# Two attention stages of one kernel: other orders of the queues, a later wait for the context loads, a first tile written out

## The chip, the cores and the metric

The kernel runs on one core of a Trainium2 chip (trn2), as one program. The metric is the time of one execution on the device in microseconds (us). A core has five engines with a queue of instructions each: PE (TensorE, matrix products and transposes), DVE (VectorE), ACT (ScalarE), POOL (GpSimd, also the gathers by index) and SP (SyncE, here the plain DMA transfers). Queues run in order, and wait for each other by semaphores.

## The reference

4096 tokens of width 256 go through four residual steps, x = x + tanh(gate) * f(layernorm(x)):

- attention 0: queries from x, keys and values from a context of 64 tokens per sequence and from x itself, RMS norm, rotary positions (`cos` and `sin` of position times frequency), softmax, 16 heads of 128, output product;
- experts 0: the best two of 8 experts per token;
- attention 1: queries from x, keys and values from the same context, 16 heads of 16, scores clipped to +-50 and masked, softmax, output product, then a layer norm of the result with gain and shift;
- experts 1: the best two of 12 experts per token, with a bound on the tokens of each.

Inputs and output are float32; many products are taken as three half-precision products (high x high, high x low, low x high).

## The kernel before

The tokens lie in 32 tiles of 128 (two sequences each). The four steps run one after the other, each in its own block; x stays on the chip in `X`.

**Attention 0** (`attention0`). `WeightSplit` loads float32 weights in pieces of 1024 columns through 5 slots; ACT makes the high half (`high_only`), DVE the low half (`low_scaled`). The pieces of the first loads are `wk` (1), `wq` (4), `wv` (1) and `wo` (4); six more belong to the later steps and are converted at the end. `RopeTables` makes sine and cosine in four parts of 8 tiles (16 entries per partition): DVE reduces the angles (`reduce`, seven dependent instructions), ACT takes the sines (`sines`), SP stores the part to a table in main memory (`store`), from which each tile reads its rows (`raw`). One set of buffers serves all parts, so a part is reduced only when the sines of the part before are made, and the sines write only when that part is stored. POOL multiplies the raw rows with the norm weights (`tables`), DVE rotates (`rotate`), POOL adds and roots.

Each engine's list for one step of the pipeline is `iteration(t, p, c)`: projections of tile t, softmax of tile p, output of tile c, so three tiles are in work. Tile 0 alone is `iteration(0, None, None)`; before it ACT and DVE convert all six pieces of `wk`, `wq`, `wv`, after it the four of `wo` and the remaining rope parts, then `iteration(1, 0, None)` and the loop follow. SP issues: positions, frequencies, five pieces, nine constants, then `load(0)`, which in its middle waits for the first rope part to be stored, and after it the sixth piece. PE waits for all six low halves before tile 0, POOL and PE for the nine constants.

**Attention 1** (`attention1`). Per tile: `fetch` and `gather` bring the two expert rows, `add_row` adds them to x, statistics and `root_x` give the scale, `standard_x` the normalised x; PE transposes it (`turn_x`), ACT and DVE make its high and low half (`high_x`, `low_x`); `query_key` makes queries and keys, ACT keeps them, `value` makes the values in the same PSUM bank; `scores`, `cap` (clip and mask), `exponentials`, `weigh` (two halves), `normalize`, `turn_context`, `result`; then layer norm of the result (`moments_d`, `center`, `root_d`, `add_delta`), the norm for the experts (`moments_y`, `root_y`, `standard_y`), `turn_y`, `high_y`, `low_y` and `route` with `keep_logits`. `add_beta` on POOL adds the shift to x in between. Transposes of x and y and the routing use one PSUM bank, `turn`. The context tile `cT` has two buffers, filled by SP (`load_context`, L1615).

`walk` runs `iteration(g, odd)`: in step n, `g[l]` is tile n - l, or None where there is none. An engine's list with its lags is the order of its queue; a larger lag means that the operation is written in a later step. The first and last steps are unrolled, the rest is a loop of two steps.

Of the kernel before, what the change touches and what calls it, by code (L numbers as in the profile page):

```python
# [13 lines left out]
P = 128  # L14
# [33 lines left out]
class RopeTables:  # L48


    TILES = 8

    def __init__(self, nc, stack, NT, rope_dram):
# [3 lines left out]
        self.parts = [slice(k, min(2 * NT, k + n)) for k in range(0, 2 * NT, n)]  # L57
# [66 lines left out]
class WeightSplit:  # L124


    PIECE, SLOTS = 1024, 5

    def __init__(self, nc, stack, tag, jobs):
# [46 lines left out]
def attention0(nc, NT, a, rope_dram, context_dram, wq, wk, wv, wo, weights, later, constants, const_done, ident, X, y1, logits):  # L176
# [21 lines left out]
    with ExitStack() as ctx:  # L198
# [104 lines left out]
        split = WeightSplit(nc, ctx, "split_a", weights + later)  # L303
        QKV, ALL, LATER = 6, 10, len(split.pieces)
        FIRST = split.SLOTS
# [4 lines left out]
        def _(sp):  # L310
            rope.load(sp, a["pos"], a["freq"])
            split.load(sp, 0, FIRST)
            sp.dma_start(ident[:, :], a["ident"]).then_inc(const_in, 16)
            for dst, src in ((router[:, :, :], gate_dram.rearrange("p (c e) -> p c e", c=DC)),
                             (gate[:, :], g_xattn.partition_broadcast(P)),
                             (qw[:, 0, :], qnw.partition_broadcast(P)), (kw[:, 0, :], knw.partition_broadcast(P)),
                             (qw[:, 1, 0:HALF], qnw[HALF:].partition_broadcast(P)),
                             (qw[:, 1, HALF:], qnw[0:HALF].partition_broadcast(P)),
                             (kw[:, 1, 0:HALF], knw[HALF:].partition_broadcast(P)),
                             (kw[:, 1, HALF:], knw[0:HALF].partition_broadcast(P))):  # L320
                sp.dma_start(dst, src).then_inc(const_in, 16)
            for s in (x_in, ctx_in, raw_in, xres_in, y1_out):
                sp.sem_inc(s, 16)
# [8 lines left out]
            def load(t, first=False):  # L332
# [33 lines left out]
            split.load(sp, FIRST, ALL)  # L366
# [3 lines left out]
            for k in range(1, len(rope.parts)):  # L370
                rope.store(sp, k)
# [21 lines left out]
        def _(pool):  # L393
# [101 lines left out]
            iteration(0, None, None)  # L495
# [7 lines left out]
        def _(pe):  # L503
# [207 lines left out]

            pe.wait_ge(split.low_made, QKV)
            iteration(0, None, None)
# [10 lines left out]
        def _(dve):  # L724
# [173 lines left out]
        def _(act):  # L898
# [184 lines left out]
def route0(nc, NT, J, logits, consts, dest, weight, expert, index, weights, ident):  # L1083
# [5 lines left out]
    with ExitStack() as ctx:  # L1089
# [29 lines left out]
        split = WeightSplit(nc, ctx, "split_b", weights)  # L1119
# [415 lines left out]
def attention1(nc, NT, k1, consts, X, sorted0, context_dram, dest, weight, wq, wk, wv, router, ident, tgates, logits,  # L1535
# [3 lines left out]
    LAGS = 6  # L1539
    STRIDE = STRIP + 2  # L1540
    with ExitStack() as ctx:
# [39 lines left out]
        v_const, a_const, s_turn, a_turn, v_turn, p_const, p_turn = map(sem, (  # L1581
            "v_const", "a_const", "s_turn", "a_turn", "v_turn", "p_const", "p_turn"))
# [11 lines left out]
        p_rx, p_rd, p_ry, p_beta = map(sem, ("p_rx", "p_rd", "p_ry", "p_beta"))  # L1594
        block = ctx.enter_context(nc.Block())
# [17 lines left out]
        def _(sp):  # L1613

            def load_context(t, odd):  # L1615

                if not (isinstance(t, int) and t < 2):
                    sp.wait_ge(e_v, last(1, t - 1, 1))
                    sp.sem_inc(s_turn, 1)
# [12 lines left out]
        def _(pool):  # L1632
# [14 lines left out]
            def move(n, s, t):  # L1647

                pool.wait_ge(s, last(3, t, 2))
                pool.sem_inc(p_turn, 1)  # L1650
# [3 lines left out]
            def gather(t):  # L1654
# [4 lines left out]
                pool.sem_inc(p_turn, 1)  # L1659
# [9 lines left out]
            def root_d(t):  # L1669
# [5 lines left out]
                pool.sem_inc(p_turn, 1)  # L1675
# [741 lines left out]
```

## Time and profile before

| | |
|---|---|
| timed runs | 1904.89, 1910.22, 1911.36 us (median 1910.22) |
| profiled execution | 1907.64 us, span 1905.9 us |
| mean granted TensorE clock | 0.972 of full speed |
| PE busy | 1706.8 us (90%) |
| DVE busy | 1269.5 us (67%) |
| ACT busy | 1071.3 us (56%) |
| POOL busy | 884.9 us (46%) |
| attention 0, start to first instruction of the next step | 0 to 1002 us |
| attention 1, first to last instruction | 1478 to 1789 us |

A line of a timeline has the start in us from the first instruction, the duration, engine, line of the kernel, operation, output<-inputs, a count where several are merged, and in brackets how long the engine stood idle before it and what ended that. Matmuls overlap: the distance between starts is the cost of one, the duration has its tail in it. SPq is the issue of a transfer, not the transfer.

### The profile page before, as it was taken

To read this page: it belongs to the slowest core of one execution; us is meant where nothing else is said; L and a number is where in the kernel's file an instruction comes from. 1 tells how busy PE (TensorE), PEld (TensorE's weight loads), DVE (VectorE), ACT (ScalarE), POOL (GpSimd) and SP (SyncE) were. 2 spreads that over 40 slices of the span, in tenths; PEclk is the share of its full clock that TensorE was granted. 3 is DMA by queue.
4 is the path that set the end of the run, shared out by engine and by line. 5 is a ranking of instruction groups with operands and counts; after the bars stand their busy time and mean duration, and the time that the engine had idled before them with its cause. 6 is when DMAs were issued, how large, how long until landed. Compare 5 with 4: busy or idle time off the path is not lost. (4 is left out here: it accounts for less than half of the span.)

```text
span 1905.9 us, 47496 instructions
## 1 busy us (share of the span) xinstructions
PE 1706.8 (90%) x13766; PEld 1245.7 (65%) x13767; DVE 1269.5 (67%) x2695; ACT 1071.3 (56%) x3154; POOL 884.9 (46%) x1239
## 2 busy tenths in 40 slices
PE   2199999999999999999978789989997699999799
PEld 1167777777777777777764455555554577777567
DVE  5577787787787778778765344444443588888666
ACT  3377777777777777677766422222222355555343
POOL 2176776776776776677630011111111455655100
PEclk9699999999999999999998899999999699999899
DMA  5110110111011011011106311111111111111001
GB/s 169 55 42 22 34 36 25 28 36 28 25 36 32 21 36 34 20 36 36 45 22 203 93 50 49 50 50 48 51 50 39 43 48 44 44 47 41 4 31 59
DMA packets 108717, 88.67 MB, mean 47 GB/s; under 512 B 48129, under 2 KB 99074, under 8 KB 108674
## 3 DMA queue, kind: packets, MB, share of 16 engines
q1 hardware_dynamic: 102146, 70.27, 12.6%
q0 software_dynamic: 6528, 17.83, 3.4%
q8 instruction: 26, 0.43, 0.1%
q14 instruction: 17, 0.14, 0.0%
HBM read 61.84 MB, written 26.21 MB: 46 GB/s over the span
## 5 line engine op out<-in xcount | busy, mean ns | idle before, releaser
L1319 POOL DMA_INDIRECT e_rows<-y,e_now x72 | 68.0, 944 | 395.3 <-DVE e_now L1454 395.0
L962 ACT ACTIVATE score<-score,nb,rqT 128x128 f32<-128x128 f32 x512 | 224.4, 448 | 1.3 <-DVE nb L788 1.3
L434 POOL TENSOR_TENSOR q<-q 128x512 f32<-128x512 f32 x128 | 159.1, 1274 | 20.0 <-DVE q L766 20.0
L1433 ACT ACTIVATE e_iThi<-e_turn_i 128x512 f16<-128x512 f32 x72 | 43.0, 597 | 217.8 <-PE e_turn_i L1378 217.8
L805 DVE TENSOR_TENSOR attnT_lo<-outp,attnT_hi 128x512 f16<-128x512 f32 x128 | 87.8, 686 | 104.7 <-ACT attnT_hi L976 104.7
L1463 DVE TENSOR_TENSOR e_iTlo<-e_turn_i,e_iThi 128x512 f16<-128x512 f32 x72 | 49.8, 692 | 158.5 <-ACT e_iThi L1433 158.5
L636 PE MATMUL outp<-wo_hi,attnT_hi 128*128 128x256 f16 x512 | 139.9, 273 | 1.4 <-DVE attnT_lo L805 1.4
L636 PE MATMUL outp<-wo_hi,attnT_lo 128*128 128x256 f16 x512 | 139.6, 273 | 0.0
L636 PE MATMUL outp<-wo_lo,attnT_hi 128*128 128x256 f16 x512 | 139.6, 273 | 0.0
L626 PE MATMUL outp<-PT,v 128*128 128x256 f32 x512 | 131.9, 380 | 3.8 <-DVE attnT_lo L805 3.8
L603 PE MATMUL score<-kT,qT 128*128 128x128 f32 x1024 | 135.2, 275 | 0.0
L603 PEld LDWEIGHTS score<-kT,qT 128*128 128x128 f32 x1024 | 126.9, 192 | 1.7
L1354 PE MATMUL e_up<-e_w_hi,e_xThi 128*128 x288 | 110.3, 383 | 16.0 <-issue 13.6
L962 ACT ACTIVATION_READ_ACCUMULATOR score<-score,nb,rqT 128x1 f32 x512 | 114.3, 223 | 0.0
L927 ACT ACTIVATE proj<-proj 128x128 f32<-128x128 f32 x256 | 69.1, 270 | 78.6 <-DVE k L766 74.9
L1354 PE MATMUL e_up<-e_w_lo,e_xThi 128*128 x288 | 110.0, 382 | 0.0
L1354 PE MATMUL e_up<-e_w_hi,e_xTlo 128*128 x288 | 109.9, 382 | 0.0
L460 POOL TENSOR_TENSOR rq<-rq,half_neg 128x8 f32<-128x8 f32 x64 | 105.1, 1641 | 5.0
L434 POOL TENSOR_TENSOR k<-k 128x512 f32<-128x512 f32 x64 | 84.4, 1319 | 45.0 <-DVE k L766 45.0
L626 PEld LDWEIGHTS outp<-PT,v 128*128 128x128 f32 x512 | 89.8, 191 | 15.3 <-ACT PT L970 2.9
L521 PE MATMUL proj<-wq_hi,kv_hi 128*128 128x512 f16 x256 | 96.9, 378 | 0.8 <-ACT sq L933 0.8
L521 PE MATMUL proj<-wq_hi,kv_lo 128*128 128x512 f16 x256 | 97.0, 379 | 0.0
(329 smaller groups left out, 5367.1 us busy)
## 6 DMA issues: line engine op xcount, KB each, us to landing
sorted<-e_result SPq DMA_DIRECT2D x72, 128.0 KB, 1.7
split_b_stage<-in_e_w SPq DMA_DIRECT2D x16, 512.0 KB, 4.1
raw<-rope_tables SPq DMA_DIRECT2D x192, 32.0 KB, 2.0
xt<-in_x SPq DMA_DIRECT2D x32, 128.0 KB, 2.3
ctx<-in_ctxT SPq DMA_DIRECT2D x32, 128.0 KB, 2.2
rope_tables<-table SPq DMA_DIRECT2D x4, 1024.0 KB, 4.4
xres<-in_x SPq DMA_DIRECT2D x32, 128.0 KB, 2.1
y<-yn SPq DMA_DIRECT2D x32, 128.0 KB, 1.7
```

The lines of the kernel that those rows point to most:

```text
L434: pool.tensor_tensor(y, y, z, ALU.add).then_inc(po_add, 1)
L460: pool.tensor_tensor(rq[:, part], rq[:, part], half_neg[:, part], ALU.pow).then_inc(po_r, 1)
L521: i = pe.matmul(out, left(c, a), right(c, b), start=(n == 0), stop=(n == len(steps) - 1))
L603: i = pe.matmul(score[w % 2][:, m * P:(m + 1) * P], qT[:, b, h:h + 2, :], kT[:, b, h // GROUP, :], start=True, stop=True)
L626: i = pe.matmul(outp[:, k * 256:(k + 1) * 256], v[:, b, g * HD0:(g + 1) * HD0], PT[:, w % 2, 2 * k:2 * k + 2, :], start=True, stop=True)
L636: i = pe.matmul(outp[:, 0:D], attnT[a][:, h, :, :], wo[b][:, h * D:(h + 1) * D], start=(h == 0 and a == b), stop=(h == H0 - 1 and a == 1))
L805: dve.tensor_tensor(attnT[1][:, part, w // 2, :], outp[:, :].rearrange("p (h s) -> p h s", h=2 * GROUP), attnT[0][:, part, w // 2, :], ALU ...
L927: i = act.activation(y, y, ACT.Square, accum_out=ssk[:, n * KV0 + h:n * KV0 + h + 1])
L962: i = act.activation(part, part, ACT.Exp, bias=nb[:, w % 2, m:m + 1], scale=rqT[:, w // 2, pair:pair + 1], accum_out=es[:, w % 2, m:m + 1])
L1319: pool.indirect_dma_start(rows[:, k, :], None, y1, bass.IndirectOffsetOnAxis(ap=now[:, k:k + 1], axis=0)).then_inc(rows_in[k], 16)
L1354: i = pe.matmul(bank[:, 0:width], left[a][:, k, c * P:(c + 1) * P], right[b][:, bass.ds(e * (chunks * width) + c * width, width)], start=( ...
L1463: dve.tensor_tensor(iT[1][:, 1 - k, :], turn_i[1 - k][:, :], iT[0][:, 1 - k, :], ALU.subtract).then_inc(dv_i, 1)
```

## The change

The rope table is made in five parts, the first of two tiles. `WeightSplit` gets six slots here. SP loads one weight piece, x and context first, then the constants and five pieces; tile 0 is written out on each engine, with conversions and the second rope part between its operations. In attention 1 the context load of tile t waits for `value(t-2)` in place of `value(t-1)`, all four queues get another order and larger lags, and y is standardised by ACT with a scale and a shift that POOL makes. (Counting semaphores that only separate waits are merged into one, `step`.)

```diff
@@ RopeTables
-    TILES = 8
+    FIRST, TILES = 2, 8
-        self.parts = [slice(k, min(2 * NT, k + n)) for k in range(0, 2 * NT, n)]
+        edges = [0, *range(2 * self.FIRST, 2 * NT, n), 2 * NT]
+        self.parts = [slice(*part) for part in zip(edges, edges[1:])]
@@ attention0
-        split = WeightSplit(nc, ctx, "split_a", weights + later)
-        QKV, ALL, LATER = 6, 10, len(split.pieces)
+        split = WeightSplit(nc, ctx, "split_a", weights + later, 6)
+        K, QK, QKV, ALL = 1, 5, 6, 10
@@ sync
-            split.load(sp, 0, FIRST)
+            split.load(sp, 0, K)
             sp.dma_start(ident[:, :], a["ident"]).then_inc(const_in, 16)
-            for dst, src in ((router[:, :, :], gate_dram.rearrange("p (c e) -> p c e", c=DC)),
...
-                sp.dma_start(dst, src).then_inc(const_in, 16)
...
                 if first:
+                    load_constants()
+                    split.load(sp, K, QKV)
                     rope.store(sp, 0)
...
             load(0, first=True)
             load_res(0)
-            split.load(sp, FIRST, ALL)
+            split.load(sp, QKV, ALL)
+            rope.store(sp, 1)
             for tile, src in constants:
                 sp.dma_start(tile[:, :], src).then_inc(const_done, 16)
             load(1)
-            for k in range(1, len(rope.parts)):
+            for k in range(2, len(rope.parts)):
                 rope.store(sp, k)
...
-            split.load(sp, ALL, ALL + FIRST)
+            split.load(sp, ALL)
...
-                if c == NT - 1:
-                    split.load(sp, ALL + FIRST)
@@ gpsimd (tile 0; the rest of it as in iteration)
-            iteration(0, None, None)
+            root_x(0)
+            low_context(0)
+            tables(0)
+            add(0, "k0")
...
@@ tensor (tile 0)
+            x_turn(0)
+            pe.wait_ge(split.low_made, K)
+            project(0, "k0")
+            project(0, "k1")
+            pe.wait_ge(split.low_made, QK)
+            project(0, "q2")
...
+            turn(0, "tk0")
             pe.wait_ge(split.low_made, QKV)
-            iteration(0, None, None)
+            project(0, "v1")
...
@@ vector (tile 0)
             rope.reduce(dve, 0)
-            split.low_scaled(dve, 0, QKV)
-            iteration(0, None, None)
+            split.low_scaled(dve, 0, K)
+            statistics(0)
+            standard_x(0)
+            split.low_scaled(dve, K, 2)
+            low_x(0)
+            split.low_scaled(dve, 2, 3)
+            rope.reduce(dve, 1)
+            split.low_scaled(dve, 3, QKV)
+            rotate(0, "k0")
...
+            sum_squares(0, 1)
+            sum_squares(0, 0)
             split.low_scaled(dve, QKV, ALL)
-            for k in range(1, len(rope.parts)):
+            for k in range(2, len(rope.parts)):
                 rope.reduce(dve, k)
@@ scalar (tile 0)
-            split.high_only(act, 0, 2)
+            split.high_only(act, 0, K)
             rope.sines(act, 0)
+            high_context(0)
+            split.high_only(act, K, 2)
+            high_x(0)
             split.high_only(act, 2, QKV)
-            iteration(0, None, None)
-            split.high_only(act, QKV, ALL)
-            for k in range(1, len(rope.parts)):
+            rope.sines(act, 1)
+            squares(0, "k0")
...
+            split.high_only(act, QKV, ALL - 2)
+            turned(0, "tk0")
...
+            values(0, 0)
+            values(0, 1)
+            split.high_only(act, ALL - 2, ALL)
+            moved_rq(0)
+            for k in range(2, len(rope.parts)):
                 rope.sines(act, k)
@@ attention1
-    LAGS = 6
+    LAGS = 10
@@ sync: load_context
-                    sp.wait_ge(e_v, last(1, t - 1, 1))
+                    sp.wait_ge(e_v, last(1, t - 2, 1))
@@ gpsimd
             def root_y(t):
                 pool.wait_ge(v_sty, last(2, t, 2))
-                power(2, p_ry, t, 2)
+                if not (isinstance(t, int) and t == 0):
+                    pool.wait_ge(a_sy, last(1, t - 1, 1))
+                power(2, p_ry, t, 3)
+                move(2, p_ry, t)
@@ scalar
+            def standard_y(t):
+                act.wait_ge(p_ry, last(3, t, 3))
+                if not (isinstance(t, int) and t == 0):
+                    act.wait_ge(e_y, last(1, t - 1, 1))
+                act.activation(yn[:, :], row(t), ACT.Identity, bias=shift[:, 2:3], scale=rstd[:, 2:3]).then_inc(a_sy, 1)
```

The vector engine's `standard_y` is taken out, its `moments_*` are cut into `stats_*` and `mean_*`, and `normalize` into `reciprocals` and `normalize`. The new order of each queue in attention 1, with the lag of the tile in brackets:

```
before
POOL root_d[4] root_x[1] gather[0] root_y[4] add_beta[1]
PE   weigh0[3] weigh1[3] route[5] scores[2] turn_x[1] turn_context[3] value[2] result[3] turn_y[4] query_key[1]
DVE  center[4] fetch[0] low_y[5] add_delta[4] standard_x[1] normalize[3] keep_logits[5] moments_y[4] cap0[2] cap1[2]
     standard_y[4] low_x[1] add_row0[0] moments_d[3] add_row1[0] moments_x[0]
ACT  high_y[5] exponentials1[3] keep_query[2] keep_key[2] high_x[1] turned_context[3] keep_value[2] exponentials0[2]
after
POOL root_x[3] root_y[8] add_beta[4] gather[1] root_d[6]
PE   turn_y[9] turn_context[6] query_key[4] route[9] result[6] weigh0[5] turn_x[3] weigh1[5] value[4] scores[4]
DVE  low_y[8] cap1[4] add_delta[6] standard_x[2] add_row0[1] fetch[0] keep_logits[8] add_row1[1] stats_d[5] stats_x[1]
     mean_d[5] stats_y[6] center[5] reciprocals[4] low_x[2] normalize[4] mean_y[6] mean_x[1] cap0[3]
ACT  high_y[8] turned_context[5] exponentials0[4] keep_query[3] exponentials1[4] keep_key[3] standard_y[7] high_x[2] keep_value[3]
```

## Rows read from the trace of the kernel before

**Rows 1.** Timeline of PE, attention 1: `scores` of the third and of the last tile (start, us, engine line operation).

```profile
1515.60 1.12 PE L1764 MATMUL a_score<-a_qT,a_kz 32*128 32x64 f32 x32 [0.38 <-issue]
...
1771.60 1.12 PE L1764 MATMUL a_score<-a_qT,a_kz 32*128 32x64 f32 x32
```

**Rows 2.** Windows: us, busy us of PE, PEld, DVE, ACT, POOL, then clock, DMA, GB/s.

```profile
1504.00:1508.00 4.00, 4.00 (x59) 3.55 (x60) 2.65 (x6) 1.01 (x3) 0.00 (x0) 0.50 0.01 5
1600.00:1700.00 100.00, 91.41 (x1477) 77.46 (x1477) 82.89 (x229) 59.18 (x160) 59.01 (x103) 1.00 0.15 43
```

**Rows 3.** Timeline of PE over one pass of attention 1.

```profile
1649.14 0.44 PE L1729 MATMUL a_turn<-ident,a_xn 128*128 128x128 f32 x2
1649.41 0.38 PE L1786 MATMUL a_fin<-ident,a_cx 128*128 128x128 f32 x2
1649.72 0.24 PE L1713 MATMUL a_proj<-a_wv_hi,a_cT 128*64 128x128 f16 x1
...
1650.65 0.69 PE L1791 MATMUL a_fin<-a_bo,a_row 1*128 1x256 f32 x2
...
1652.24 0.38 PE L1800 MATMUL a_turn<-ident,a_yn 128*128 128x128 f32 x2
1653.18 0.23 PE L1713 MATMUL a_proj<-a_xThi,a_wq_hi 128*128 128x128 f16 x1 [0.55 <-DMA a_cT<-context_parts]
...
1654.62 1.85 PE L1777 MATMUL a_outp<-a_vz,a_E 128*64 128x34 f32 x32
1656.40 0.18 PE L1807 MATMUL a_turn<-gate_hi,yThi 128*128 128x12 f16 x1
...
1656.93 1.12 PE L1764 MATMUL a_score<-a_qT,a_kz 32*128 32x64 f32 x32 [0.20 <-ACT a_kz L2014]
```

**Rows 4.** Waits in attention 1: engine, line, what for, total us, times, longest.

```profile
PE a_proj L1713 <- DMA a_cT<-context_parts: 14.9, 26, 0.7
```

**Rows 5.** Timeline of all engines, first 38 us.

```profile
8.05 0.97 SPq L321 DMA_DIRECT2D kw<-in_knw  x2
...
14.32 0.38 POOL L472 TENSOR_SCALAR qw<-qw 128x64 f32<-128x64 f32 x1 [13.40 <-DMA kw<-in_knw]
...
14.96 0.40 SPq L119 DMA_DIRECT2D rope_tables<-table  x1
...
19.42 0.56 SPq L350 DMA_DIRECT2D raw<-rope_tables  x1
...
23.84 0.43 SPq L148 DMA_DIRECT2D split_a_stage<-in_wv  x1
...
27.77 1.06 ACT L161 ACTIVATE wv_hi<-split_a_stage 128x1024 f16<-128x1024 f32 x1 [10.00 <-DMA split_a_stage<-in_wv]
...
37.60 0.69 DVE L765 TENSOR_TENSOR k<-proj,tab 128x512 f32<-128x512 f32 x1 [3.62 <-PE proj L521]
```

**Rows 6.** Timeline of DVE between tile 0 and tile 1 of attention 0.

```profile
57.52 4.63 DVE L167 SCALAR_TENSOR_TENSOR wo_lo<-split_a_stage,wo_hi 128x1024 f16<-128x1024 f32 x4 [8.61 <-ACT wo_hi L161]
62.07 1.22 DVE L95 TENSOR_TENSOR angle<-pos_f,freq 128x1024 f32<-128x1024 f32 x1
...
72.36 1.23 DVE L95 TENSOR_TENSOR angle<-pos_f,freq 128x1024 f32<-128x1024 f32 x1 [3.11 <-ACT table L114]
...
94.80 0.43 DVE L732 BATCH_NORM_STATS2 stats<-xt 128x6 f32<-128x256 f32 x1 [4.96 <-ACT tgate L1046]
```

**Rows 7.** Timeline of ACT, end of tile 0 of attention 0.

```profile
55.39 0.18 ACT L954 ACTIVATE rqT<-turnA 128x16 f32<-128x16 f32 x1 [2.53 <-PE turnA L588]
```

**Rows 8.** Groups of instructions in attention 1 (busy us in total, mean ns of one).

```profile
L1661 POOL DMA_INDIRECT a_rows<-sorted,a_now x64 | 64.8, 1013 | 27.6 <-issue 16.9 <-DVE a_now L1845 9.8 <-POOL a_vz L1639 0.8
...
L2014 ACT ACTIVATE a_kz<-a_proj,a_key_bias,a_key_scale 128x128 f32<-128x128 f32 x128 | 48.3, 470 | 0.0
...
L1927 DVE TENSOR_SCALAR a_yn<-X,a_mv,a_rstd 128x256 f32 (+1 forms) x32 | 20.3, 636 | 1.9 <-POOL a_rstd L1645 1.9
...
L1676 POOL TENSOR_SCALAR a_rstd<-a_mv,a_rs 128x1 f32<-128x1 f32 x32 | 12.6, 393 | 79.9 <-DVE a_mv L1901 79.9
```

More of the change, by code:

```diff
@@ L493, in iteration @@
                     root_q(t, 0)
-            iteration(0, None, None)
+            root_x(0)
+            low_context(0)
+            tables(0)
+            add(0, "k0")
+            root_k(0, 0)
+            scale_k(0, 0)
+            add(0, "k1")
+            root_k(0, 1)
+            add(0, "q0")
+            add(0, "q3")
+            add(0, "q2")
+            add(0, "q1")
+            scale_k(0, 1)
+            root_q(0, 1)
+            root_q(0, 0)
             iteration(1, 0, None)
@@ L1690, in iteration @@
             def iteration(g, odd):
+                if g[3] is not None:
+                    root_x(g[3])
+                if g[8] is not None:
+                    root_y(g[8])
                 if g[4] is not None:
-                    root_d(g[4])
+                    add_beta(g[4])
                 if g[1] is not None:
-                    root_x(g[1])
-                if g[0] is not None:
-                    gather(g[0])
-                if g[4] is not None:
-                    root_y(g[4])
-                if g[1] is not None:
-                    add_beta(g[1])
+                    gather(g[1])
+                if g[6] is not None:
+                    root_d(g[6])
             pool.wait_ge(p_const, 6)
@@ L1797, in turn_y @@
                 read_out(*users)
[L1798 removed]
+                pe.wait_ge(a_sy, last(1, t, 1))
                 for k in range(DC):
@@ L1811, in iteration @@
             def iteration(g, odd):
+                if g[9] is not None:
+                    turn_y(g[9], (v_xlo, g[4]), (v_ylo, g[10]), (v_log, g[10]))
+                if g[6] is not None:
+                    turn_context(g[6])
+                if g[4] is not None:
+                    query_key(g[4], (odd + 4) % 2)
+                if g[9] is not None:
+                    route(g[9], (v_ylo, g[9]), (v_log, g[10]), (v_xlo, g[4]))
+                if g[6] is not None:
+                    result(g[6])
+                if g[5] is not None:
+                    weigh(g[5], 0)
                 if g[3] is not None:
-                    weigh(g[3], 0)
-                    weigh(g[3], 1)
+                    turn_x(g[3], (v_log, g[9]), (v_ylo, g[9]), (v_xlo, g[4]))
                 if g[5] is not None:
-                    route(g[5], (v_ylo, g[5]), (v_log, g[6]), (v_xlo, g[2]))
-                if g[2] is not None:
-                    scores(g[2])
-                if g[1] is not None:
-                    turn_x(g[1], (v_log, g[5]), (v_xlo, g[2]), (v_ylo, g[5]))
-                if g[3] is not None:
-                    turn_context(g[3])
-                if g[2] is not None:
-                    value(g[2], (odd + 2) % 2)
-                if g[3] is not None:
-                    result(g[3])
+                    weigh(g[5], 1)
                 if g[4] is not None:
-                    turn_y(g[4], (v_xlo, g[1]), (v_log, g[5]), (v_ylo, g[5]))
-                if g[1] is not None:
-                    query_key(g[1], (odd + 1) % 2)
+                    value(g[4], (odd + 4) % 2)
+                    scores(g[4])
             walk(pe, iteration)
@@ L1940, in iteration @@
             def iteration(g, odd):
+                if g[8] is not None:
+                    low_y(g[8])
                 if g[4] is not None:
[L1942 removed]
+                    cap(g[4], 1)
+                if g[6] is not None:
+                    add_delta(g[6])
+                if g[2] is not None:
+                    standard_x(g[2])
+                if g[1] is not None:
+                    add_row(g[1], 0)
                 if g[0] is not None:
                     fetch(g[0])
+                if g[8] is not None:
+                    keep_logits(g[8])
+                if g[1] is not None:
+                    add_row(g[1], 1)
                 if g[5] is not None:
[L1946 to L1948 removed]
+                    stats_d(g[5])
+                if g[1] is not None:
+                    stats_x(g[1])
+                if g[5] is not None:
+                    mean_d(g[5])
+                if g[6] is not None:
+                    stats_y(g[6])
+                if g[5] is not None:
+                    center(g[5])
+                if g[4] is not None:
+                    reciprocals(g[4])
+                if g[2] is not None:
+                    low_x(g[2])
+                if g[4] is not None:
+                    normalize(g[4])
+                if g[6] is not None:
+                    mean_y(g[6])
                 if g[1] is not None:
[L1950 removed]
+                    mean_x(g[1])
                 if g[3] is not None:
[L1952 to L1970 removed]
+                    cap(g[3], 0)
             fetch(0, ahead=True)
```

150 lines of the change are left out of this document (80 added, 70 removed).

## The prediction

> **What bounds the kernel now.** I read the page's 40 slices and chain first, then the waits and the timelines of the two places that the diff touches: the start of attention 0 and the whole of attention 1. The page shows TensorE (PE) busy nearly everywhere, so elsewhere an edit on another engine pays nothing; the two places are where PE stands still or waits.
>
> In attention 1 each tile costs one pass of PE's list. From the third tile's `scores` to the last one's, 29 passes take 1771.60 - 1515.60 = 256.0 us, 8.83 us each [rows 1]. PE is busy for 91% of it, VectorE (DVE) for 83%, ScalarE (ACT) and GpSimd (POOL) for 59% [rows 2], so PE's list sets the pace. The reader should see one pass in its starts [rows 3]: `turn_x` 0.27, `turn_context` 0.31, `value` 0.93, `result` 1.59, `turn_y` at most 0.38, then an idle 0.55 until the context tile lands, `query_key` 1.44, both `weigh` 1.78, `route` 0.33, an idle 0.20 until ACT has written the keys, `scores` the remaining 1.04 (8.83 - 7.79). The 0.55 is no accident of this pass: 26 of the tiles wait so, 14.9 us together [rows 4]. Its cause is in the code: the load of tile t is issued only when `value(t-1)` is done, a `result` and a `turn_y` before `query_key(t)`.
>
> At the start of attention 0 the sixth weight piece is issued behind the first rope store and the raw loads, at 23.84, and lands at 27.77; tile 0's first rotation starts at 37.60 [rows 5]. Afterwards DVE waits 8.61 us for ACT to convert `wo`, then reduces three rope parts one after the other, 10.29 us each (72.36 - 62.07), and starts tile 1 at 94.80 [rows 6]. PE has nothing to do from about 55 [rows 7] to there.
>
> **The change in attention 1.** Edits that have one answer go together: the new order of the four queues, the later wait of the loads, and the deeper lags.
> Removed: the load of t now waits for `value(t-2)`, a whole pass earlier, so it lands passes before its use and the 0.55 goes. The key wait of 0.20 goes too: `value` and `scores` now stand last, behind `result`, `weigh(0)`, `turn_x`, `weigh(1)` (1.59 + 0.89 + 0.27 + 0.89) and `route`, nearly 4 us after `query_key`, in which ACT needs query 0.6, one exponential 0.6 and keys 1.5. What is left is 8.83 - 0.55 - 0.20 = 8.08 us by [rows 3]; 7.9 if the tails before the two waits overlap the next operation as other tails do. I take 8.0.
>
> Does another engine take PE's place? I lay one pass out from PE's `turn_y` at 0. `scores` of the pass before ends at 0.1; DVE caps to 0.9 while PE transposes and ACT makes the high part; `low_y` ends at 1.4, and `route` wants it at 2.1. `turn_context` gives ACT its input at 0.8; done at 1.5, wanted by `result` at 2.4. Exponentials end at 2.1 and 3.4, wanted at 4.0 and 5.1. Keys end at 4.9, wanted at 6.0. `weigh(1)` ends at 6.1; reciprocal, `low_x`, `normalize` are over at 7.1, wanted by the next `turn_context` at 8.3. `keep_value` ends at 7.9, wanted at 8.6. Every wait has at least 0.7 us to spare. DVE loses `standard_y` (L1927), 0.64 us [rows 8], and the waits between a statistics instruction and its aggregate, which are now filled: 6.2 us of issue in 8.0. ACT gains `standard_y`. It has no row there; bounds are the two-pointer activation of 128 columns, 0.47 [rows 8], and twice that; I take 0.58, as half of it is fixed. ACT's 59% of 8.83 is 5.2, with it 5.8. POOL gains a multiplication like L1676, 0.39 [rows 8]: 5.2 + 0.4, and with the gaps between its two gathers 6.6 of 8.0. Behind `root_y` on POOL are `add_beta` and the gather: the gather waits for DVE's rows in any case, until 3.9 in the pass, and its rows are used over 6 us later. SP has only the loads.
>
> Fill and drain. POOL now issues two more gathers (1.01 each [rows 8], with gaps 2.3) before the first `root_x`, so the first `turn_x` is some 1.7 us later; later passes make up for part, as the fourth one is already nearly full. For the third `scores` I take 2 us later; the bounds are 0 and 7, the latter if a whole pass of about 7 us of PE work, which has no `turn_y` and `route` yet, takes twice its time. PE runs this fill at half clock: 0.50 granted between 1504 and 1508 with PE busy all 4.00 us [rows 2]. The drain's chain (cap, exponential, weigh, normalise, result, centre, root, transpose, route) is the same; the shift and the hop to ACT add 0.5. The four more passes of the deeper pipeline hold no work of their own.
> A rule of the Trainium skill speaks against the deeper pipeline: "TensorE: Matmul & The Clock Gate", section "What's actually happening", says that the slow clock is the default and sustained activity releases it; a fill with PE work spread thinner would keep 1.2 GHz longer. As far as 0.50 in this fill goes the trace agrees; by the rule the third `scores` would be 7 us late instead of 2 and the sum 5 us worse.
> Sum: 29 x (8.83 - 8.0) - 2 - 0.5 = 21.6 us gained; bounds 29 x (8.83 - 8.3) - 7.5 = 8 and 29 x (8.83 - 7.85) = 28.
>
> **The change in attention 0.** SP's order: one weight piece, x and context, then eight constants (issued up to 8.05 + 0.97 now), the other five pieces, and only then the rope store. Before, the five first pieces and the constants behind them had landed by 14.32 [rows 5]; now the five pieces are issued from about 8 to 10 and land between 16.6 (1.8 us a piece) and 20.5 (the 12.7 us that five pieces and the constants took). The rope store is a quarter as large (two tiles for eight; 4.46 us from its issue to the first raw load before [rows 5]) and comes behind them; six raw loads at 0.63 and their landing follow, then POOL's six tables of 0.45: the tables are ready at about 26 to 33. DVE meanwhile: small reduction, pieces 1 to 3, the 16-entry part of 10.29 - 3.11 = 7.2 us, three more pieces at 1.16, and is free for the rotation at about 26. So DVE and tables come out nearly together; I take 27 for the rotation, 10.6 us before 37.60. PE's first two products are done by then, though at the slow clock.
> From the rotation to the end of `wo`'s low part the time was 62.07 - 37.60 = 24.5. POOL's additions in between stay. Of ACT's wait of 2.53 for `rq` [rows 7] about 0.95 goes, as the values no longer stand behind it, and two of four `wo` pieces (2 x 1.16 [rows 6]) are converted while ACT waits anyway: 3.3 us.
> Part 1's reduction and sines move beside tile 0, where ACT has room before the rotations. Three parts stay behind it, the last with 12 entries in place of 16: a quarter of 10.29, 2.5 us. The sixth slot lets the last weight piece of layer 1 be loaded early; its wait lay beside the last tile's out-projection and counts nothing, and if that cover were gone it would be a gain.
> Sum: 10.6 + 3.3 + 2.5 = 16.4 us; bounds 10 (tables at 33) and 18. The rest of attention 0 starts earlier and is as long as before.
>
> **Sum.** The profiled execution took 1907.64 us (span 1905.9), between the timed runs, 2.6 under their median of 1910.22. 1907.6 - 21.6 - 16.4 = 1869.6; I say 1870.
>
> **Rivals.**
> 1. Another engine becomes the bound in attention 1: DVE, whose caps wait for `scores` and whose statistics wait for `result`, loses more than its 1.8 us of room to POOL at the same time. For it: DVE is busy for 83% now [rows 2], and its own waits add to that. Against: `standard_y` leaves it, and its statistics no longer wait for themselves. At 8.45 us a tile the gain is 29 x 0.38 - 2.5 = 8.5, the time 1883.
> 2. The start is not sooner: constants, pieces and store interfere, and tables come at 37 as before. For it: constants behind five pieces landed 5 us after the last was issued. Then 5.8 of the 16.4 stay: 1880.
> 3. Slower: PE stalls at `route`. It now stands in the same pass as its own `turn_y`, with only 2.1 us of PE's other work between, and needs ACT's high and DVE's low part, the latter behind `cap`, which waits for `scores`. It decides once the stall passes 8.83 + (16.4 - 2.5)/29 - 8.0 = 1.3 us a tile, that is, once `low_y` ends later than 3.4 in the pass instead of 1.4; with DVE 2.7 late the stall is 2.0, and the time 1907.6 + 29 x 1.17 + 2.5 - 16.4 = 1928. For it: DVE is the second busiest engine. Against: its room of 1.8 us lies just ahead of `cap`.
> 4. The loads' wait goes but PE's idle time only moves, to `query_key` behind `keep_value` (0.7 us to spare): 8.83 stays, and with attention 0's gain 1907.6 + 2.5 - 16.4 = 1894.
>
> **How the numbers follow.** Forecast 0.78 (own range 1860 to 1880), rival 1 0.09, rival 2 0.06, rival 3 0.04, rival 4 0.03. All but rival 3 are faster by more than 0.3%, 5.7 us, about the least that can be told from no change here; I leave 0.02 for an end within it: faster 0.94, same 0.02, slower 0.04. The range takes in the bounds of both sums on the low side nearly in full (1907.6 - 46 = 1862, and 2 us of run spread) and rivals 1 and 2 on the high side: 1859 to 1889.
>
> **What would show it.** Right: no wait of PE for the context tile; `scores` to `scores` 7.9 to 8.1 us; 1771.60 - 1515.60 shrinks to about 232; first rotation near 27, first statistics of tile 1 near 78. Wrong in the first sum: a period over 8.3, with PE waiting at `route` for `low_y`, at `turn_context` for DVE, or at `query_key` for ACT; or third `scores` over 7 us later in the stage. Wrong in the second: a POOL table or a weight piece of tile 0 landing after 33, or DVE still waiting for `wo`.

## The result, and the profile after

The changed kernel takes 1882.71 us in the median (four runs, 1881.06 to 1885.03) against 1907.56 for the kernel before on the same chip: ratio 0.987, 95% interval 0.9844 to 0.9896. The profiled execution took 1881.06 us, span 1878.4 against 1905.9: 27.5 us less. 1870 was forecast: it is faster, but by two thirds of what was forecast.

Where the 27.5 us come from, by the first and last instructions of the stages in both traces (us):

| stretch | before | after | gain | forecast |
|---|---|---|---|---|
| start to first statistics of tile 1 | 94.80 | 85.93 | 8.87 | 16.4 |
| tile 1 to the last logits of attention 0 | 906.87 | 909.13 | -2.26 | 0 |
| from there to attention 1 | 476.68 | 476.21 | 0.47 | 0 |
| attention 1: first instruction to third `scores` | 37.25 | 35.42 | 1.83 | -2 |
| 29 passes | 256.00 | 235.53 | 20.47 | 24.1 |
| last `scores` to the last logits | 17.25 | 19.71 | -2.46 | -0.5 |

The 0.6 that are left lie behind attention 1. So attention 1 came out near the forecast, 19.8 us for 21.6, and attention 0 gave 6.6 of 16.4.

The period of attention 1 first, PE's timeline, third and last `scores`; they answer to [rows 1]:

```profile
1506.69 1.12 PE L1838 MATMUL a_score<-a_qT,a_kz 32*128 32x64 f32 x32
...
1742.22 1.12 PE L1838 MATMUL a_score<-a_qT,a_kz 32*128 32x64 f32 x32
```

That is 8.12 us a pass. The passes are not alike: the first are 7.6 (no `turn_y` and `route` yet), the last 7.9 and 7.2, and the full ones in the middle 8.25. The window of [rows 2] shows what holds the full ones (columns as there: busy us of PE, of PEld, which is PE's loading of weights, of DVE, ACT and POOL, then the granted clock):

```profile
1600.00:1700.00 100.00, 100.00 (x1568) 84.28 (x1567) 78.83 (x232) 67.78 (x184) 64.93 (x120) 1.00 0.16 47
```

PE never stands still, so both waits of [rows 3] are gone, and with them that of [rows 4]. What is left is PE's own list. One pass of it, to lay beside [rows 3]:

```profile
1637.87 0.44 PE L1874 MATMUL a_turn<-ident,a_yn 128*128 128x128 f32 x2
1638.14 0.38 PE L1860 MATMUL a_fin<-ident,a_cx 128*128 128x128 f32 x2
1638.36 0.22 PE L1787 MATMUL a_proj<-a_xThi,a_wq_hi 128*128 128x128 f16 x1
...
1639.77 0.18 PE L1881 MATMUL a_turn<-gate_hi,yThi 128*128 128x12 f16 x1
...
1640.27 0.69 PE L1865 MATMUL a_fin<-a_bo,a_row 1*128 1x256 f32 x2
...
1641.95 1.12 PE L1851 MATMUL a_outp<-a_vz,a_E 128*64 128x34 f32 x16
1643.00 0.44 PE L1803 MATMUL a_turn<-ident,a_xn 128*128 128x128 f32 x2
...
1645.09 1.12 PE L1838 MATMUL a_score<-a_qT,a_kz 32*128 32x64 f32 x32
```

From `weigh(0)` to the next `scores` at 1645.09 it takes 3.14 us for work that cost 1.78 + 0.27 + 0.93 = 2.98 in [rows 3]; `route` takes 0.50 for 0.33, `result` 1.68 for 1.59, while the two transposes ahead of `query_key` take 0.2 less. The idle times of the weight loads show a place (PEld, us in total, times, longest):

```profile
PEld a_outp L1851 <- issue: 14.8, 59, 0.3
```

Each of the two `weigh` has a lead of 0.25 us in which no weights are loaded. Whether that is what the pass pays for, experiments 7 and 8 ask.

The start of attention 0. SP issues the rope store at 11.39, the first raw load follows at 19.84, and the raw rows land at 25.1. Then POOL makes the six tables:

```profile
25.10 0.65 POOL L426 TENSOR_TENSOR tab<-raw,qw 128x128 f32<-128x128 f32 x1 [10.28 <-DMA raw<-rope_tables]
25.72 1.44 POOL L428 TENSOR_TENSOR tab<-raw,qw 128x128 f32<-128x128 f32 x1
...
28.51 1.43 POOL L428 TENSOR_TENSOR tab<-raw,kw 128x128 f32<-128x128 f32 x1
...
30.32 0.45 POOL L428 TENSOR_TENSOR tab<-raw,kw 128x128 f32<-128x128 f32 x1
```

Three take 1.43 or 1.44 where 0.45 was counted, just while DVE makes three low parts beside them. DVE from there to tile 1, which answers to the last rows of [rows 5, 6]:

```profile
25.36 2.88 DVE L169 SCALAR_TENSOR_TENSOR wq_lo<-split_a_stage,wq_hi 128x1024 f16<-128x1024 f32 x2
28.16 1.47 DVE L169 SCALAR_TENSOR_TENSOR wv_lo<-split_a_stage,wv_hi 128x1024 f16<-128x1024 f32 x1
30.86 0.69 DVE L803 TENSOR_TENSOR k<-proj,tab 128x512 f32<-128x512 f32 x1 [1.22 <-issue]
...
43.13 3.40 DVE L169 SCALAR_TENSOR_TENSOR wo_lo<-split_a_stage,wo_hi 128x1024 f16<-128x1024 f32 x2
53.04 2.36 DVE L169 SCALAR_TENSOR_TENSOR wo_lo<-split_a_stage,wo_hi 128x1024 f16<-128x1024 f32 x2 [6.50 <-ACT wo_hi L163]
55.31 1.22 DVE L96 TENSOR_TENSOR angle<-pos_f,freq 128x1024 f32<-128x1024 f32 x1
...
85.93 0.43 DVE L770 BATCH_NORM_STATS2 stats<-xt 128x6 f32<-128x256 f32 x1 [4.32 <-ACT tgate L1117]
```

The first rotation is 6.7 us earlier than before, the first reduction behind tile 0 also (62.07 to 55.31): nothing was gained in between. DVE still waits 6.50 us for ACT's second pair of `wo` pieces, which stands behind the values; why these came no sooner is told where the prediction's steps are gone through.

### The profile page after: what moved, and what is told of

It is laid out like the page before. It is cut to its first block and busy times, and to the rows that moved or that the text cites. A ratio compares the mean times of both kernels' runs of the same rounds, so it can differ in the third digit from the quotient of the medians.

```text
span 1878.4 us, 47603 instructions
## 1 busy us (share of the span) xinstructions
PE 1713.8 (91%) x13766; PEld 1249.0 (66%) x13767; DVE 1245.3 (66%) x2670; ACT 1082.9 (58%) x3189; POOL 896.7 (48%) x1271
## 3 DMA queue, kind: packets, MB, share of 16 engines
q1 hardware_dynamic: 102162, 70.27, 12.8%
## 5 line engine op out<-in xcount | busy, mean ns | idle before, releaser
L1732 POOL DMA_INDIRECT a_rows<-sorted,a_now x64 | 63.7, 995 | 76.3 <-DVE X L1926 65.7
```

What stands on the lines that cost most here:

```text
L1732: pool.indirect_dma_start(rows[:, k, :], None, sorted0, bass.IndirectOffsetOnAxis(ap=now[:, k:k + 1], axis=0)).then_inc(rows_in[k], 16)
```

## Experiments

Each ran in five rounds beside the kernel before; ratios are to that, with the 95% interval. The changed kernel stands at 0.987.

**1. Attention 1 alone** (the kernel before with the function `attention1` of the change).

> The kernel before with attention 1 alone taken from the change (attention 0 as before). Theory 1, the two parts add: the changed kernel's trace gives attention 1 293.0 us from its first VectorE instruction to the first of the last stage, against 313.4 before, so this run should gain 20.4: 1887, with the period of TensorE's pass at 8.1 and the first statistics of tile 1 at 94.8 as before. Rival, the parts are not additive because the clock granted in the fill of attention 1 depends on what ran before: a fill that is 2 us or more longer than 35.4 (first VectorE instruction to third scores), and 1890 or more.

Measured: 1891.43 us, ratio 0.992 (0.9907 to 0.9933). The period is 8.13, the first instruction to the third `scores` 35.5, the stage as long as in the changed kernel. Of the 4 us that are missing to 1887, 1.9 are in no edited place: in the profiled run attention 1 begins at 1480.26, 1.9 later than before, since tile 1 of attention 0 took 1.0 longer and its last out-projection, whose code is that of before, began at half clock (6.74 us for 5.14; DVE waited 1.57 us for it). The other 2 are the distance of that run, the fastest of the five (1889.47), to the median.

**2. The load's wait alone**, in the old order:

```diff
-                    sp.wait_ge(e_v, last(1, t - 1, 1))
+                    sp.wait_ge(e_v, last(1, t - 2, 1))
```

> The kernel before with one edit: the context load of tile t waits for value(t-2) in place of value(t-1). Theory 1: TensorE's list sets the pace and 26 waits of 0.55 to 0.57 us go, 14.9 us in all, the key wait of 0.20 stays: period 8.83 to 8.3, 1893. Rival: the idle time only moves, to route, scores or turn_y, because VectorE at 83% busy is close behind: period 8.6 to 8.83, 1901 to 1907, with new waits of TensorE for VectorE.

Measured: 1900.23 us, ratio 0.9961 (0.9946 to 0.9977): less than half of what theory 1 said. PE's waits from 1500 to 1770:

```profile
PE a_turn L1807 <- DVE yTlo L1932: 5.4, 12, 0.5
```

Beside two single waits of 0.6 and 0.4 that is all: the waits for context and keys are gone, and every second pass now waits 0.45 us at `route` for DVE's `low_y`: passes of 8.10 and 8.83 in turn. So the rival was half right, and rival 4 of the prediction has its place: in the old order VectorE is close behind. Two passes took 11.3 and 12.8 us, with PE at half clock in part of them while busy; at the mean of the others they would have taken 7 us less. The first of them (the third number from the end is the granted clock):

```profile
1545.00:1560.00 15.00, 14.86 (x186) 12.24 (x181) 10.42 (x29) 7.51 (x20) 7.68 (x14) 0.77 0.17 49
```

**3. The new order with the old wait** (in the changed kernel the diff above, the other way round).

> The changed kernel with the load of tile t again behind value(t-1). Theory 1: in the new order value ends 1.5 us before the next query_key, and a load takes 2.2 us from issue to landing, so TensorE stands 0.7 to 1.0 us in 30 passes: 1882 + 21 to 30 = 1903 to 1912, all of attention 1's gain lost. Rival: the new order alone carries the gain and the later wait only guards it: 1882 to 1886.

Measured: 1914.18 us, ratio 1.0037 (1.0025 to 1.005): a little slower than before, as theory 1 said and a little beyond its range. PE waits again:

```profile
PE a_proj L1787 <- DMA a_cT<-context_parts: 19.4, 22, 1.2
PE a_proj L1787 <- issue: 7.6, 7, 1.5
```

The passes take 9.0, and two of 13.8 and 10.8 lie in a stretch at half clock; at 9.0 they would have taken 6.6 us less, and the profiled run would be about level with the kernel before. With `value` at the end of the list there is less time to hide the load, not more. Experiments 2 and 3 together: neither the wait nor the order is worth 20 us alone; the order needs the wait, and the wait needs an order in which DVE is not next.

**4. y standardised by VectorE** (the instruction of before, L1927, put between `center` and `reciprocals`; `turn_y` and `root_y` wait for it instead of for ACT).

> The changed kernel with the standardisation of y back on VectorE (between its centring and its reciprocal), all orders else kept. Theory 1: TensorE's list is the bound with room elsewhere, VectorE goes from 79% to 85% busy, ScalarE from 68% to 60%, and the period stays at 8.1 to 8.2: 1880 to 1886. Rival: VectorE's 0.5 us more stands ahead of normalize, for which turn_context waits, and comes through in part: 0.3 to 0.5 us a pass, 1892 to 1897.

Measured: 1882.28 us (five runs of 1881.2 to 1883.9, one of 1901.1), ratio 0.9888 (0.9857 to 0.9918), as the changed kernel; period 8.12 to the hundredth. The window from 1600 to 1700:

```profile
1600.00:1700.00 100.00, 100.00 (x1573) 84.47 (x1572) 85.28 (x245) 61.50 (x169) 66.80 (x121) 1.00 0.15 47
```

DVE at 85% for 79% and PE still without a gap: moving y to ACT is worth nothing in the new order.

**5. Rope part 2 ahead of the last two `wo` pieces** on DVE:

```diff
-            split.low_scaled(dve, QKV, ALL)
-            for k in range(2, len(rope.parts)):
+            split.low_scaled(dve, QKV, ALL - 2)
+            rope.reduce(dve, 2)
+            split.low_scaled(dve, ALL - 2, ALL)
+            for k in range(3, len(rope.parts)):
```

> The changed kernel with VectorE's reduction of rope part 2 put ahead of its last two wo pieces, for which it waits 6.5 us for ScalarE. Theory 1: tile 1's start is set by the three reductions behind tile 0, pitch 10.3 us each; part 2 then starts at 46.6 in place of 55.3, its sines at 53.8, the two wo pieces (2.4 us) fall into the 3.1 us in which VectorE waits for the sines; tile 1's first statistics at 77 to 78 in place of 85.9, the run 8 us faster, 1874 to 1876. Rival: the start of tile 1 is held by something else that stands late (loads behind the rope store, ScalarE's table switch, TensorE's wait for the last wo piece): 85, and 1882.

Measured: 1871.68 us, ratio 0.9808 (0.9794 to 0.9822), 11 us better than the changed kernel.

```profile
46.30 1.22 DVE L96 TENSOR_TENSOR angle<-pos_f,freq 128x1024 f32<-128x1024 f32 x1
...
53.44 2.35 DVE L169 SCALAR_TENSOR_TENSOR wo_lo<-split_a_stage,wo_hi 128x1024 f16<-128x1024 f32 x2
56.63 1.23 DVE L96 TENSOR_TENSOR angle<-pos_f,freq 128x1024 f32<-128x1024 f32 x1 [0.84 <-ACT table L115]
...
76.96 0.43 DVE L770 BATCH_NORM_STATS2 stats<-xt 128x6 f32<-128x256 f32 x1 [4.32 <-ACT tgate L1119]
```

Tile 1 starts 8.97 earlier, with the first rotation where it was (30.80): 6.5 us are the wait for `wo`, and 2.4 the two low parts, which now lie in DVE's wait for the sines (0.84 left of 3.11). So the place of that wait in DVE's list set tile 1's start.

**6. No low parts beside the tables** (all six low parts ahead of part 1's reduction).

> The changed kernel with VectorE's low parts of all six first weight pieces ahead of the reduction of rope part 1, so that they no longer run beside GpSimd's six tables. Theory 1: the four tables at 1.43 us were held up by the low parts that VectorE made at the same time (2.88 and 1.47 us for three); without them the tables take 0.45 each, 25.1 to 28, and the first rotation follows the end of the reduction, near 28.7 in place of 30.9; 2 us less. Rival A: the reduction holds GpSimd up just as well, first rotation at 30 to 31. Rival B: 2 us here are not seen in the end, as they lie ahead of the wait for wo: tile 1's start is 85.9 and the time 1882.

Measured: 1882.0 us, ratio 0.9863 (0.9842 to 0.9884), no change. Rival A holds: the tables now run beside the reduction and are nearly as slow (1.43 twice, 0.90), the rotation is at 30.57, and tile 1 at 86.02. As the rotation hardly moved, rival B was not put to the test.

**7. and 8. Where `turn_x` stands** in PE's list: behind both `weigh`, and ahead of both.

> The changed kernel with turn_x behind both weigh, which then stand side by side as before. Theory 1: splitting them costs TensorE 0.15 to 0.3 us a pass (weigh 1.05 + 0.9 and turn_x 0.37, against 1.77 and 0.27 before), so the period falls from 8.26 to 8.0 to 8.1: 1875 to 1879. Rival: the pass costs the same, because the lead-in only moves to value behind turn_x: 8.26, 1882. Second rival: turn_x 0.9 us later makes VectorE's low part, and normalize behind it, late for turn_context: over 8.3, 1885 or more.

Measured: 1876.4 us, ratio 0.9839 (0.9822 to 0.9856), period 8.04.

> The changed kernel with turn_x ahead of both weigh instead of between them. Theory 1: as for the pair above, the period falls to 8.0 to 8.1, as the two weigh stand side by side: 1875 to 1879. Rival: turn_x then needs VectorE's keep_logits, over at the very moment at which result ends, so TensorE waits 0.1 to 0.3 us there and nothing is gained: 1882.

Measured: 1873.2 us, ratio 0.9817 (0.98 to 0.9834), period 7.87; full passes 8.04 in place of 8.26, the early ones 7.11 in place of 7.58. PEld's waits in 7, then in 8:

```profile
PEld a_outp L1851 <- issue: 10.0, 30, 0.3
PEld a_proj L1787 <- issue: 5.0, 30, 0.2
```

```profile
PEld a_turn L1803 <- issue: 9.2, 21, 0.5
PEld a_outp L1851 <- issue: 5.2, 30, 0.3
```

One lead is left for `weigh` instead of two. In 7, `value` behind `turn_x` has one of its own; in 8, `turn_x` has one in two thirds of the passes, put down to issue, and once (0.7) to DVE's logits; the early passes, which have no logits yet, save 0.47 instead of 0.22, so the rival is right in part. But in sum these leads are no shorter (14.8 us in the changed kernel, 15.0 in 7, 14.4 in 8), so they do not account for the gain. What the experiments show is that the place of `turn_x` is worth 0.09 to 0.25 us of the period. In a full pass the two `weigh`, `turn_x` and `value` take 3.14 in the changed kernel, 3.08 in 7 and 2.81 in 8 (where `result` takes 0.09 more); why, was not taken apart.

**9. Both edits that helped** (5 and 8 together).

> The changed kernel with both edits that helped: VectorE's rope part 2 ahead of its last two wo pieces, and turn_x ahead of both weigh. Theory 1: they act in stages that don't touch and add: 11.0 and 9.5 us under 1882.5, so 1862, with tile 1's first statistics at 77 and a period of 7.87. Rival: part of either gain was the luck of where TensorE's clock fell, and is not repeated: 1866 to 1872.

Measured: 1864.12 us, ratio 0.9768 (0.9755 to 0.9781), tile 1 at 77.55, period 7.87. The gains add, but for some 2 us; this beats the changed kernel by 1%.

**10. The gate's tanh early on ACT**, on top of 9.

> As best, and ScalarE computes the gate's tanh behind its first weight pieces, where it waits 5.3 us for VectorE, in place of behind the last sines. Theory 1: VectorE's wait of 4.32 us ahead of tile 1 falls away, ScalarE's 1.7 us for the table load and two small instructions too; tile 1's first statistics at 72 to 75 and 1.7 to 3 us off the end: 1859 to 1861. Rival: ScalarE loads its table for the exponentials all the same, at tile 1's start, on the path: statistics earlier, but tile 1's first rotation and the end the same, 1862.

Measured: 1862.98 us, ratio 0.9758 (0.9745 to 0.9771): not to be told from 9, though its last reduction ended 1.1 us later. VectorE's first statistics come at 74.30, but its first reciprocal at 80.33 (9: 80.90), as ScalarE then loads the table for the exponentials in their way:

```profile
77.14 1.28 ACT L1016 ACT_TABLE_LOAD   x1
78.44 0.43 ACT L1016 ACTIVATE score<-score,nb,rqT 128x128 f32<-128x128 f32 x1
```

**11. DVE still while POOL makes the tables**, on top of 9 (the low parts of pieces 4 to 6 behind the rotation of k).

> As best, and VectorE makes the low parts of weight pieces 4 to 6 behind the rotation of both halves of k, so that it does nothing while GpSimd makes tile 0's tables. Theory 1, VectorE's instructions on 1024 columns hold GpSimd's multiplications up: all six tables take 0.45 us, first rotation at 27.9 in place of 30.8; as the low parts (4.4 us) then stand ahead of q2, 0 to 1.5 us of it reaches tile 1. Rival: GpSimd's tables are slow for another reason (the raw loads that land at that time): 1.43 each again, rotation at 30.8, and the end is 2 us later than best.

Measured: 1865.86 us, ratio 0.9781 (0.9767 to 0.9794). POOL's six tables, to lay beside the lines above:

```profile
25.16 0.53 POOL L426 TENSOR_TENSOR tab<-raw,qw 128x128 f32<-128x128 f32 x1 [10.40 <-DMA raw<-rope_tables]
25.66 0.45 POOL L428 TENSOR_TENSOR tab<-raw,qw 128x128 f32<-128x128 f32 x1
...
27.31 0.46 POOL L428 TENSOR_TENSOR tab<-raw,kw 128x128 f32<-128x128 f32 x1
```

The raw rows landed at the same moment and the tables are at full pace: what slowed them was DVE. The first rotation is at 27.86 and the end is none the better. That does not show that the 3 us were off the path: the three low parts now stand behind that rotation, and the next one, of q2, comes at 35.55 (9: 33.21).

**12. Attention 0 alone** (the changed kernel with `attention1` of before).

> The changed kernel with attention 1 as before: attention 0's part alone. Theory 1, the parts add: 1882.5 - 1891.4 = 8.9 us gained, 1898; tile 1's first statistics at 85.9, period 8.83. Rival: attention 1's fill or period changes with the moment at which it starts: 1901 or more, or 1895 or less, with a period other than 8.83.

Measured: 1901.35 us, ratio 0.9965 (0.9951 to 0.9979). Tile 1 starts at 85.99 as in the changed kernel; the old attention 1 took 38.5 us to its third `scores` (37.25 before) and 8.87 a pass, 2.4 us together. So the rival's numbers came (1901, a period other than 8.83), and of the 8.8 us by which tile 1 starts sooner 6.4 reach the end. The two parts alone save 6.4 and 15.1 us of medians, both together 24.9; with 2.5 to 2.7 us of uncertainty on each of the two and 5 on the changed kernel this neither shows nor excludes that they help each other.

## Why the prediction was right, and where it was wrong

The time of 1882.71 lies above the 1860 to 1880 that the forecast gave itself, and inside 1859 to 1889 only through the room left for rivals 1 and 2. That rival 1 names 1883 is chance: its period of 8.45 did not come. The mechanism in attention 1 was right and its size nearly so, in part by luck; in attention 0 two terms of the sum failed.

- **Load wait and new order (29 x 0.83): right in kind, 3.6 us too large.** No wait of PE is left, as said. The full pass is 8.25 and not 8.0: 0.08 of that is the tails that I let overlap (the rows gave 8.08), and the rest is that I priced PE's operations as they stood in the old order. `weigh(0)`, `turn_x`, `weigh(1)` entered with `value` as 2.98 and cost 3.14; `route` and `result` are dearer by 0.26, the two transposes cheaper by 0.2. Experiments 7 and 8 move `turn_x` and the period falls to 8.04 and 7.87; the rest was not tested. And there was luck: 29 full passes would have gained 16.8 us; the thinner passes at both ends, which the sum did not count, give 3.7 more.
- **ACT for `standard_y`:** entered as 0.58 (with half of 0.47 fixed, as I wrote, it would be 0.70), it takes 0.62 (median of 32) and costs nothing; nor does it gain (experiment 4). Rivals 1 and 3 are out: DVE has room even with y back on it.
- **Rival 2** (the start is not sooner) is out as it was put, the tables come at 30.8 and not at 37; but attention 0's gain, 6.6 us, is near the 5.8 that it left.
- **Rival 4** (the idle time only moves) got 0.03. For the change as made it is out; for the wait alone it is half of what happened, at `route`, not at `query_key`.
- **Fill: -2 forecast, +1.83 measured, by the clock.** POOL's two gathers come first, and the first `turn_x` is 2.2 us later in the stage (11.1 for 8.9; 1.7 was said). But PE left half clock earlier. The windows in the fill, before and then after, have the clock as the third number from the end:

```profile
1500.00:1508.00 8.00, 8.00 (x97) 7.29 (x96) 3.23 (x7) 3.27 (x10) 3.02 (x4) 0.50 0.11 34
```

```profile
1493.00:1500.00 7.00, 6.75 (x114) 6.26 (x113) 4.22 (x11) 4.36 (x12) 3.47 (x6) 0.84 0.23 68
1500.00:1507.00 7.00, 7.00 (x111) 5.80 (x106) 4.89 (x14) 4.27 (x12) 3.53 (x6) 1.00 0.19 53
```

  At 22 to 30 us of the stage PE was busy all the time before, and at 0.50; afterwards 0.84 and then full. By the rule I quoted ("TensorE: Matmul & The Clock Gate", section "What's actually happening", of the Trainium skill) a thinner fill would stay slow for longer; the trace does not bear that out here: in the stage's first 21 us PE was busy for 7.9 before and for 7.0 now. Nor is it shown that the new order brings the full clock sooner. Experiment 2 has the order of before, its stage begins at 1477.43, and its third `scores` come 33.38 us later:

```profile
1510.81 1.12 PE L1764 MATMUL a_score<-a_qT,a_kz 32*128 32x64 f32 x32 [0.38 <-issue]
```

  In experiment 12, with that order too, it is 38.46; the traces with the new order and the new wait have 34.98 to 35.54. Beside experiment 2 the new fill is 2.04 us later, as forecast: the term was right where the clock rose at about the same time, and the 1.83 gained come from a later rise in the profile of before. Whether the new order has a part in that or it was luck, three traces of the old order do not tell.
- **Drain: -0.5 forecast, -2.46 measured.** Behind the last `scores` PE fell to half clock (0.56 granted from 1750 to 1760, PE busy for 4.8 us of it), and the last two tiles' y come one after the other (last logits at 1759.54 and 1761.93). In experiments 1, 5 and 6, which have the same lists, this stretch takes 19.68, 22.84 and 21.27 us; the clock fell about 9 us behind the last `scores` in 1, as in the changed kernel, and 3 to 4 us behind it in 5 and 6. Not tested by itself.
- **First rotation at 27: the step that failed, first half.** It came at 30.86. The raw rows landed at 25.1 and the tables were ready at 30.8, within the 26 to 33 that I gave; but six tables at 0.45 were counted as if POOL were alone, and they took 5.7 us in place of 2.7. And DVE, which I had free at about 26, was so only at 29.63, so quick tables alone would have brought 1.2 us at most. Its list held a wait that I had not counted: the normalised x needs POOL's root, and POOL's list begins with the constants, which landed at 12.54.

```profile
12.54 0.38 POOL L477 TENSOR_SCALAR qw<-qw 128x64 f32<-128x64 f32 x1 [11.62 <-DMA kw<-in_knw]
14.21 0.75 DVE L778 TENSOR_SCALAR xn<-xt,mv,rstd 128x256 f32<-128x256 f32 x1 [5.78 <-POOL rstd L411]
```

  Experiment 11 puts the rotation at 27.86 by stilling DVE; what an earlier rotation is worth it does not show, as the low parts follow.
- **The 3.3 us between rotation and the end of `wo`: the step that failed, second half.** The rotation came 6.7 us sooner and the reduction 6.8: in sum none of the 3.3 came. What I had priced is there: from the values to the end of `wo` it takes 4.33 us for 6.60, and the values, which no longer stand behind `rq`, come 1.02 sooner behind their product. But from the rotation to that product (52.95 before, 49.48 now) it takes 3.27 us more, and I had counted that stretch as unchanged. PE's next products behind q2 started at a distance of 0.43 us, 0.22 before, with 0.50 granted from 25 to 35 us, after PE had waited 6.81 us for the low part of `wq`; in experiment 9 the same products have 0.22. That, less waits that fell away, and a smaller such delay later cost 1.6. The other 1.67 lie at the two `wo` pieces that ACT was to convert "while ACT waits anyway": they stand ahead of `kT`, and PE waits for `kT`.

```profile
28.29 0.61 PE L540 MATMUL proj<-wq_hi,kv_hi 128*128 128x512 f16 x1 [6.81 <-DVE wq_lo L169]
...
41.54 1.99 ACT L163 ACTIVATE wo_hi<-split_a_stage 128x1024 f16<-128x1024 f32 x2
43.43 0.59 ACT L997 ACTIVATE kT<-turnA 128x512 f32<-128x512 f32 x1
44.17 0.77 PE L597 MATMUL turnA<-ident,q 128*128 128x128 f32 x4 [2.36 <-ACT kT L997]
...
49.48 0.38 PE L540 MATMUL proj<-wv_hi,kv_hi 128*128 128x512 f16 x1
50.98 1.08 ACT L991 ACTIVATE v<-proj 128x512 f32<-128x512 f32 x2 [1.59 <-PE proj L540]
```

  Before:

```profile
52.95 0.38 PE L521 MATMUL proj<-wv_hi,kv_hi 128*128 128x512 f16 x1
55.47 1.08 ACT L939 ACTIVATE v<-proj 128x512 f32<-128x512 f32 x2
```

  This is read from the two traces; no run takes the two losses apart. I named "DVE still waiting for `wo`" as what would show the sum wrong; it did, and experiment 5 gets 8.97 us out of it.
- **Shorter last part: 2.5 forecast, 2.1 measured** (62.07 to 94.80, now 55.31 to 85.93).
- **The rest as long as before: 2.26 us short.** Of that 0.85 lie between the first statistics of tile 1 and those of tile 2, and 1.4 in the last out-projection, which began at half clock (0.21 us from start to start, later and before 0.11), with the same instructions:

```profile
983.62 0.42 PE L655 MATMUL outp<-wo_lo,attnT_hi 128*128 128x256 f16 x1
983.84 0.42 PE L655 MATMUL outp<-wo_hi,attnT_lo 128*128 128x256 f16 x1
...
986.72 0.27 PE L655 MATMUL outp<-wo_lo,attnT_hi 128*128 128x256 f16 x1
986.82 0.27 PE L655 MATMUL outp<-wo_hi,attnT_lo 128*128 128x256 f16 x1
```

  Experiment 1 has such a stretch in a kernel whose attention 0 is that of before, experiments 5 and 9 have none: not the change's doing, as far as these runs show.
- **The sixth weight slot:** counted nothing, and gained nothing; DVE waits 3.40 us for that out-projection instead of for the piece.

Sum of the misses, in us: 3.6 for the passes, 2.0 for the drain, 9.8 for attention 0 (rotation 3.9, `wo` 3.3, last part 0.4, the rest 2.3), less 3.8 for the fill and 1.1 outside the two: 10.5, by which 38.0 fell to 27.5.

## What to carry to other kernels

Removing a wait from a list that another engine follows closely moves the wait; look for who is next before pricing it, and price each operation by its new neighbour. When a start is moved forward, follow the chain to the instruction that ends last (here a wait of 6.5 us on another engine's queue) and put work into that wait. Work put into an engine's wait is free only if no other engine waits for what that engine does next (here `kT`, behind two `wo` pieces). The price of an instruction on GpSimd holds only for what VectorE did beside it when it was measured.

## What the hardware showed that I had not expected

- POOL's 128x128 multiplication with both inputs in SBUF takes 0.45 us beside an idle DVE and 1.43 to 1.44 beside DVE's 1024-column instructions with two tensors from SBUF, and these themselves go from 1.22 to 1.44 to 1.47. "SBUF — State Buffer", section "Who interferes with whom", of the Trainium skill says that an instruction of VectorE with two inputs from SBUF contends with GpSimd's reads; the trace agrees, and a table then takes about as long as one of VectorE's instructions.
- TensorE's clock can fall to half soon after a short wait and stay there through gapless work: in experiment 3 PE waited 1.20 us until 1517.90, then was busy 16.00 of 16.00 us at 0.52, and 1.00 was granted in the next 14.

```profile
1520.00:1536.00 16.00, 16.00 (x137) 13.08 (x136) 6.14 (x19) 7.04 (x19) 5.24 (x10) 0.52 0.09 27
```

  Such a stretch costs a pass of attention 1 between 2 and 5 us. Between the third and the last `scores` it came in experiments 2 and 3 alone; there most waits of the same length had none behind them, and in the kernel before, with 26 waits of up to 0.7 us, there was none either. What sets it off stays open.
